# Eight-core windowed attention and convolution kernel: VectorE's norm statistics and two depthwise taps take other places in its order of work

### What is the reference?

```python
# block: shifted 7x7 windows, 3 heads, C = 96, hidden 384
xn  = layer_norm(x, ln1_g, ln1_b)                       # over the 96 channels
q, k, v = split(windows(roll(xn)) @ qkv_w + qkv_b)
p   = softmax(q * scale @ k.T + bias + mask)            # 49 x 49, a window and a head
x1  = x + unroll((p @ v) @ proj_w + proj_b)
y   = x1 + gelu(layer_norm(x1, ln2_g, ln2_b) @ fc1_w + fc1_b) @ fc2_w + fc2_b
# convolution: relu, 3x3 depthwise (9 taps), 1x1 pointwise, batch norm
out = batch_norm(depthwise(relu(y)) @ pw_kernel)
```

### What was edited?

No instruction of VectorE is added or taken away; several take another place in its step, and one wait is split in two. The first three of the seven first-norm statistics stood at the end of the step before (for steps 2 and later), the next three between the last maximum and the first softmax sum, and the last behind that sum. Now two stand ahead of the first sum and the other five one by one between the sums and the reciprocals. The second subtraction for the transposed x1 (`x1_rest(t, 1)`) comes ahead of the first norm's `norm_parts`. Rows 5 and 6 of tap 6 stood ahead of the residual sum (`add_x`) and now stand between `norm_parts` and `norm_between` of the second norm; rows 5 and 6 of tap 7 move from there to between `norm_between` and `norm_squares`. The second norm's statistics of rows 0 to 3 now wait for the first half of the residual sum alone.

```diff
--- before.py
+++ after.py
@@ -1356,8 +1356,9 @@
 
                 if not has(t):
                     return
-                dve.wait_ge(x1_ready, nth(t, 2, 1))
-                norm_sums(1, t, x1[:, t % 2])
+                for half, (first, n) in enumerate(HALVES):
+                    dve.wait_ge(x1_ready, nth(t, 2, half))
+                    norm_sums(1, t, x1[:, t % 2], first, first + n)
 
             def maxima(t, phase):
 
@@ -1442,17 +1443,21 @@
                     return last_sums(t, phase)
                 if t != 1:
                     maxima(t, phase)
-                first_sums(t, 3 if t > 1 else 0, 6)
+                first_sums(t, 0, 2)
                 add_up(t, 0)
+                first_sums(t, 2, 3)
+                invert(t, 0)
+                first_sums(t, 3, 4)
+                add_up(t, 1)
+                first_sums(t, 4, 5)
+                invert(t, 1)
+                first_sums(t, 5, 6)
+                add_up(t, 2)
                 first_sums(t, 6, WS)
-                invert(t, 0)
-                add_up(t, 1)
-                invert(t, 1)
-                add_up(t, 2)
                 invert(t, 2)
                 x1_rest(t, 0)
+                x1_rest(t, 1)
                 first_part(t, norm_parts)
-                x1_rest(t, 1)
                 tap(t, phase, 1)
                 first_part(t, norm_between)
                 tap(t, phase, 2)
@@ -1472,17 +1477,16 @@
                 if t == NS - 2:
                     add_x(t, phase)
                     return second_sums(t)
-                tap(t, phase, 6)
+                tap(t, phase, 6, 0, TOP_ROWS)
                 add_x(t, phase)
                 second_sums(t)
                 second_part(t, norm_parts)
+                tap(t, phase, 6, TOP_ROWS, WS)
+                second_part(t, norm_between)
                 tap(t, phase, 7, TOP_ROWS, WS)
-                second_part(t, norm_between)
                 second_part(t, norm_squares)
                 tap(t, phase, 7, 0, TOP_ROWS)
                 tap(t, phase, 8)
-                if t > 0:
-                    first_sums(t + 1, 0, 3)
 
             steps(dve, step, before={-2: set_attention, -1: set_weights, 0: lambda: build_table(0)})
```

### What does the profiler show before the change?

One profiled execution on the slowest core, in us unless ns is written; L12 is line 12 of the kernel. 1 busy time (PEld: TensorE's weight loads), 2 busy tenths in 40 slices (PEclk: granted clock), 3 DMA queues, 4 the chain that ended last, 5 costly groups with the idle time before them and its releaser, 6 DMA issues.

```text
span 701.1 us, 29723 instructions; the slowest of 8 cores (696.1 to 701.1 us)
## 1 busy us (share of the span) xinstructions
PE 662.7 (95%) x10432; PEld 510.4 (73%) x10432; DVE 637.0 (91%) x1789; ACT 543.2 (77%) x1131; POOL 406.3 (58%) x336
## 2 busy tenths in 40 slices
PE   4779999999999999999999999999999999999897
PEld 3467778677778787777787877777787777776676
DVE  6767599999999999999999999999999999999996
ACT  1545888888888888888889888778887778887762
POOL 2844569667666675675666656655666766644210
PEclk9978999999999999999999999999999999999999
DMA  4100101111111111111111111111111111111011
GB/s 102 31 26 19 32 14 47 48 39 40 45 40 48 32 47 48 47 31 45 41 47 32 47 47 41 39 45 41 30 47 48 31 45 40 32 30 31 7 39 60
DMA packets 18347, 28.06 MB, mean 40 GB/s; under 512 B 5196, under 2 KB 11244, under 8 KB 18204
## 3 DMA queue, kind: packets, MB, share of 16 engines
q1 hardware_dynamic: 17916, 25.47, 12.6%
q10 hardware_dynamic: 288, 0.70, 0.3%
HBM read 10.52 MB, written 9.63 MB: 29 GB/s over the span
## 4 chain that ended last, share of the span: by engine, by line
PE 37%; DVE 27%; issue 19%; DMA 6%; SPq 4%; POOL 3%; ACT 2%; DVEq 1%; ACTq 0%; POOLq 0%
DVE acc L1235 6%; DMA x_in<-x 6%; PE psum L528 5%; DVE stats L1254 4%; PE psum L716 4%; PE psum L520 4%; DVE ssum L1204 3%; PE psum L579 3%; DVE x L1352 3%; PE psum L589 3%; DVE prob L1186 3%; PE psum L522 3%; PE psum L521 3%; PE psum L698 3%; DVE smax L1196 2%
## 5 line engine op out<-in xcount | busy, mean ns | idle before, releaser
L1235 DVE SCALAR_TENSOR_TENSOR acc<-ymap,channel_pack,acc 96x560 f32<-96x560 f32 x480 | 273.0, 617 | 3.5 <-issue 0.5
L1546 POOL TENSOR_TENSOR rstd<-squares,minus_half 112x7 f32<-112x7 f32 x64 | 117.8, 1841 | 208.2 <-DVE squares L1279 208.2
L528 PE MATMUL psum<-hT,lane_pack 128*96 128x336 f32 (+1 forms) x384 | 137.0, 492 | 0.0
L893 ACT ACTIVATE hT<-psum,bfc 128x448 f32<-128x448 f32 (+1 forms) x192 | 102.2, 593 | 18.6 <-PE psum L522 18.3
L1524 POOL TENSOR_TENSOR prob<-prob,smax 128x392 f32<-128x392 f32 x94 | 78.6, 851 | 37.0 <-DVE smax L1196 34.3
L528 PEld LDWEIGHTS psum<-hT,lane_pack 128*96 128x96 f32 x384 | 59.9, 163 | 42.7 <-issue 27.2
L1534 POOL TENSOR_TENSOR prob<-prob,srec 128x392 f32<-128x392 f32 x96 | 81.3, 851 | 11.3 <-DVE srec L1212 7.7
L520 PE MATMUL psum<-x1T_high,w_high 128*128 128x448 f32 (+1 forms) x192 | 76.2, 397 | 1.7 <-DVE x1T_low L1247 0.9
L1555 POOL TENSOR_TENSOR xn<-x_in,rstd 112x288 f32<-112x288 f32 x32 | 74.3, 2321 | 4.6
L825 ACT ACTIVATE prob<-prob 128x392 f32<-128x392 f32 x96 | 51.5, 537 | 20.2 <-POOL prob L1524 19.7
L953 ACT ACTIVATE ymap<-psum,channel_pack 96x315 f32<-96x315 f32 (+2 forms) x34 | 19.3, 567 | 61.2 <-PE psum L528 61.2
(11 more groups left out here) (128 smaller groups left out, 1415.3 us busy)
## 6 DMA issues: line engine op xcount, KB each, us to landing
out<-o_tile SPq DMA_DIRECT2D x31, 294.0 KB, 2.8
x_in<-x SPq DMA_DIRECT2D x32, 275.6 KB
k<-qk SPq DMA_DIRECT2D x64, 49.0 KB, 1.9
ymap<-ymap SPq DMA_DIRECT2D x32, 85.5 KB, 2.1
x_in<-x SPq DMA_DIRECT2D x32, 10.5 KB
x_in<-x SPq DMA_DIRECT2D x32, 7.9 KB
channel_pack<-by_channel ACTq DMA_DIRECT2D x1, 440.5 KB, 3.7
lane_pack<-by_lane ACTq DMA_DIRECT2D x1, 245.5 KB, 5.2
```

The costliest lines, as they stand in the source:

```text
L528: return pe.matmul(y_tiles[:, first:first + n], w2[:, m, :], hT[:, m, first * PT_:(first + n) * PT_].rearrange("p (j x) -> p j x", j=n), s ...
L893: act.activation(hT[:, m, first * PT_:(first + n) * PT_], bank[hidden_bank(t, i)][:, 0:n * PT_], ACT.Gelu_apprx_tanh, bias=bfc1[:, m:m + 1 ...
L1235: done = dve.scalar_tensor_tensor(out=dst, in0=src, scalar=taps[:, i:i + 1], in1=dst, op0=ALU.mult, op1=ALU.add)
L1546: pool.tensor_tensor(b["rstd"][:], b["squares"][:], minus_half[0:PT_], ALU.pow)\
```

### How long did it take before?

| | us |
|---|---|
| time before, median of 3 (lowest, highest) | 701.23 (700.09, 703.17) |
| the profiled execution | 702.7 |
| its span, the slowest core (core 5) | 701.1 |
| busy: TensorE (PE) | 662.7 (95%) |
| busy: VectorE (DVE) | 637.0 (91%) |
| busy: ScalarE (ACT) | 543.2 (77%) |
| busy: GpSimd (POOL) | 406.3 (58%) |

### What did the forecast say?

The prediction took VectorE's order to hold the steps, TensorE close behind. Gaps up to 0.64 us a step and a 0.5 us earlier softmax, capped at 0.42, counted as 0.32 in 28 steps: 9 us, giving 692 us, between 686 and 700.

### Faster or slower?

New time over old: 0.9689, so faster.

The changed kernel took 679.68 us (median), the kernel before 702.11 us over the runs beside it: a ratio of 0.9689, with a 95% interval from 0.9649 to 0.9729, so 22 us less. The forecast was 692 us between 686 and 700: the right way, but less than half of the gain. The profiled execution of the changed kernel took 678.54 us, its slowest core (core 3) 677.0 us. TensorE's granted clock was 0.992 to 0.995 on the eight cores, against 0.987 to 0.993 before.

The account below looks back on a forecast made before the run.

Parts of the forecast that it names:

- VectorE's order holds the steps: Middle of the kernel: VectorE waits for no matmul, so its order sets the 20.17 us step, TensorE close behind.
- TensorE's pace: TensorE, every step: can go through one in about 19.75 us, the distance of the scores at 365.54 and 385.29.
- The step before, 20.17 us: Kernel before: the residual sum comes 32 times between 42.8 and 668.0 us, so a step takes 625.2 / 31 = 20.17 us.
- a cap of 0.42 us a step: Each step: TensorE's 19.75 us limits both savings to 20.17 - 19.75 = 0.42 us.
- the forecast counted 0.32: Saving expected of the 0.42 us a step: 0.32 us, in 28 steps, 9 us in all.
- The gaps named in the forecast: VectorE's idle before squares (3.8), reciprocals (5.3), x1 statistics (2.3) and for the load (2.6): up to 0.64 us a step.
- three statistics leave the front of the maxima: Before the softmax: three statistics of about 0.17 us leave, so GpSimd and ScalarE start about 0.5 us earlier.
- Wait for the load of x: VectorE, some 22 steps: its 2.6 us wait for the load should go, since the statistics come 3 us later.
- The adverse case of the forecast: Sums to reciprocals: five statistics delay GpSimd's division and TensorE's transposes 0.15 us a step, 705 us; chance of slower 0.06.

### Why the gain was more than twice the forecast

The main cause: in the kernel before, a step lasted as long as VectorE's order of work, 20.24 us in the middle of the kernel, while TensorE needs 19.49 us. The forecast allowed TensorE no less than 19.75 us, so it capped the gain of a step at 0.42 us where 0.75 was to be had. VectorE's order had idle places, and the change put work that stood elsewhere into them, until TensorE held the step. The middle steps fell to 19.57 us, 18.1 us over 27 steps; the first three gave 4.5 us and the last one 1.8 us. With only the first norm's statistics moved to their new places the kernel took 686.7 us of 701.9 before, and the second norm's chain on top of that (a part of a tap in each of its two gaps, its statistics waiting for half of the residual sum) brought it to 681.0 us; the swap of `norm_parts` behind the second subtraction, added last, brought 1.3 us (679.7 us), no more than the spread of the times.

What holds the step is shown from both sides. In the kernel before, VectorE's time moved the kernel's time, though not one for one: with the two lines swapped VectorE's differences took 14.9 us less and the kernel 7.6 us less, and an unused subtraction that then took 0.69 us a step turned 695.6 us into 704.0 us. In the changed kernel VectorE has slack: 14.4 us of slow differences put back cost 1.3 us, TensorE is busy for 499.35 us of the 500 between 100 and 600 us (490.45 before), and the chain of waits is on TensorE for 88% of the span instead of 37%.

Point by point:

- That VectorE's order holds the steps, with TensorE close behind, was right. The direction was right for that reason.
- TensorE's pace, read as 19.75 us from one pair of scores, was the step of the forecast that failed. The pair was one step that is longer than most without a wait of TensorE over 0.1 us in it: the same step takes 19.73 to 19.75 us in six of the eight kernels that were profiled, the changed one among them. 14 steps of the changed kernel are between 19.49 and 19.50 us, and once the pipeline is full no middle step of any of the eight kernels is under 19.48 us on any core. The trace of the kernel before had a shorter pair too, 19.49 us apart:

```profile
146.09 1.36 PE L411 MATMUL psum<-k,qk 32*49 32x49 f32 x96
165.58 1.36 PE L411 MATMUL psum<-k,qk 32*49 32x49 f32 x96
```

- The step before, 20.17 us as a mean over all 31 distances, was too short as well, since it held the short ones at both ends (17.4 us the last). The middle ones take 20.24 us, and more towards the end: mostly 20.5 to 21.0 us, where each step holds one more tap, 0.78 to 1.02 us, for the last strip; in the changed kernel the same steps take 19.5 to 19.9 us. The two errors made a cap of 0.42 us a step; with the right numbers it is 20.24 - 19.49 = 0.75 us, of which 0.67 was reached.
- Of the 0.42 us the forecast counted 0.32, without a row for the rest, and in 28 steps: 9 us, where the 27 middle steps gave 18.1. It had no term for the ends of the kernel, where the first three steps and the last gave another 6.3 us.
- The gaps named in the forecast did close. Over 450 us the idle time before the first norm's statistics, the second norm's statistics, the reciprocals and the squares fell from 14.0 to 0.4 us. That their sum, 0.64 us a step, is near the measured 0.67 is luck: VectorE saved more than these gaps, and what it saved beyond TensorE's pace came back as waits, 9.4 us for exponentials and 6.3 us for the second copy of x1, 0.68 us a step.
- That three statistics leave the front of the maxima was taken as an earlier start for GpSimd and ScalarE. It was more than that: they were nearly gone from VectorE's step, since among the sums they cost little. The sums wait for exponentials that come 0.9 us apart, and two statistics fit between two sums (the distance of the second and third sum is 0.89 us with them and 0.90 us without). With the three statistics taken from the front of the maxima and put ahead of the first sum, the kernel took 694.4 us; with them spread among the sums, 686.7 us.
- Wait for the load of x: counted only in the middle (2.6 us). Over the whole span it fell from 12.9 to 4.8 us; 3.95, 1.80 and 2.06 us of the 12.9 stood in the first steps. Of the 3.95, some 2 us is that this load landed at another time (50.69 us before, 48.66 us after, behind the same order of work), and in the kernel before TensorE's granted clock was 0.50 for 6.8 us right behind that wait (53.4 to 60.2 us), where the changed kernel had 1.00. At half the clock, my estimate from these figures is that the stretch cost up to 3.4 us (6.8 / 2). So not all of the 4.5 us of the first steps belongs to the change, and how much does is open: with the swap alone, where that order is the one of before, the first three distances took 57.35 us instead of 59.59, and on the core of the kernel before whose clock didn't fall there, 57.75.
- Not foreseen was the slow difference of the first norm's statistics (`diff`): 0.69 us instead of 0.17, a wait behind GpSimd. Taken away alone it was worth 7.6 us, and in the company of the rest 1.3 us, within the spread, because by then TensorE held the step.
- The adverse case of the forecast, five statistics that delay the reciprocals and with them TensorE, did not come in the time. The stretch from the last maximum to the first subtraction for x1 lasts 3.03 us before (351.53 to 354.56, and as a median), with four statistics in it. After, with seven, it lasts 3.04 us where VectorE waits for no exponential (341.19 to 344.23), but 3.59 us as a median: in most steps VectorE now waits for exponentials there, and GpSimd waits longer for reciprocals (9.3 us in 150 to 600 us, 2.0 before). TensorE, busy throughout, lost nothing by it.

### What carries over to other kernels?

Take an engine's own pace from the shortest of the steps in which the pipeline is full, not from one pair (the steps while it fills or empties hold less work, 309 and 310 matmuls instead of 323, and took 18.83 and 19.00 us here), and the length of a step from the middle ones alone; the gain of a change is capped by the difference of the two. Look for an engine that follows another at a pace slower than its own (here sums behind exponentials, 0.90 us apart, where they can follow each other at 0.77 us): short independent work put between costs little there (0.13 us for 0.48 us of work), while the same work put in one piece ahead of them cost 0.23 us. And when several fixes address one bottleneck, their gains don't add: 7.6 us alone became 1.3 us, within the spread, once the next engine held the step.

### What did the hardware show?

- A VectorE instruction of 7 elements a partition with two SBUF inputs took 0.69 us instead of 0.15 to 0.17 beside a GpSimd multiplication on SBUF, and ended 0.02 us behind it, step after step. An instruction with one SBUF input in the same place took 0.15 us. The Trainium skill, page "SBUF — State Buffer", section "Who interferes with whom", has that two SBUF inputs of VectorE contend with GpSimd's reads, and, for the modes that use both ports, that the second engine is blocked for the whole instruction of the first; the trace shows the same here, the wait going up to the end of the division that ran. Two inputs alone don't lengthen an instruction: VectorE's long taps, which read two tiles in SBUF, took 0.79 us in the median both beside GpSimd's instructions (161 times) and without one (78 times). Why those went through isn't shown by these runs.
- A reciprocal that follows its own sum starts 0.11 us after the sum's end (354.33 to 354.44), and the squares behind `between` 0.17 us after it. An independent statistic in that place makes the pair no longer (0.66 us for 0.67). The page "VectorE: DVE Perf Modes" of the Trainium skill, section "The DRAIN you can't avoid", has that a semaphore after each of eight copies cost nothing against one after the last. For these short instructions, each of which reads what the one before it wrote, the idle time before the squares, 3.8 us in 22 steps, went to 0.1 us once a tap stood in between. So here waiting for the instruction just before has a cost, and the measurement decides; whether the semaphore or the result itself is what is waited for, no run here separates.
